# Recurrence over pairs of steps, spectral norms on 63 partitions, last contexts on VectorE and second residuals off TensorE, in a two-layer block

### What is the reference?

```python
x = layernorm(x + causal_attention(x))                 # 16 heads of 8, low-rank keys and values
x = layernorm(x + gelu(x @ U1 @ V1 + b1) @ U2 @ V2 + b2)
A, Bw, C = (W / sigma(W) for W in (W_A, W_B, W_C))     # sigma: 10 power iterations, each norm + 1e-12
xb = einsum('bti,hi->bth', x, Bw)
h_t = h_{t-1} @ A.T + xb_t                             # 512 steps
x = layernorm(x + einsum('bth,oh->bto', hs, C))
x = layernorm(x + (silu(x @ wg.T) * (x @ wu.T)) @ wd.T)    # int weights / 127
```

### What does the change do?

The recurrence steps over pairs of tokens: a state is kept for odd tokens only (two groups of 128 pairs), with weights A B and C A and C B made by three products ("products"). Even tokens get C A times the state before, and C B times their own input ("direct"). Blocks now hold alternate tokens. The 63 squared norms of the three matrices lie on 63 partitions, take one root, are spread by a product and run through one scan on VectorE. GpSimd scales the weights, VectorE copies the last contexts, VectorE adds the residuals of the second stage, the residuals of stages 2 and 3 (counted from 0) stay products, and b2 is added on GpSimd. Four filler products in the score tiles go, one at the start is added. Every engine has a new order.

```diff
-LEVELS = (7, 8, 9, 9)
-POWERS = max(LEVELS) - 1
+LEVELS = (7, 8)
+POWERS = max(LEVELS)
+RESIDUAL_ON_PE = tuple((stage, i) for stage in (2, 3) for i in range(4))
-WARM_START, WARM_FOLD, WARM_HIGH, WARM_MID = 5, 1, 2, 1
-WARM_TILES = (12, 14, 16, 18)
+WARM_START, WARM_FOLD, WARM_HIGH, WARM_MID = 6, 1, 2, 1
+WARM_TILES = ()
...
-            def scale(k):
-                ...
-                nc.gpsimd.tensor_scalar(scales[:, k:k + 1], before, eps_scaled[:, :], nrm[:, k:k + 1], ALU.mult, ALU.add)
+            def roots():
+                nc.gpsimd.tensor_tensor(nrm[:, :], nsq[:, :], halves[0:3 * NORMS, :], ALU.pow)._wait_ge(s_spr, 6)
+            def scale_w(to):
+                nc.gpsimd.tensor_scalar(wn[:, to, :], wabc[:, src, :], rsig[:, m:m + 1], None, ALU.mult)._wait_ge(s_spr, 8)
...
+            def norms():
+                v.tensor_tensor_scan(scales[:, :], eps_scaled[:, 0:1].to_broadcast([3, NORMS]), misc[0:3, 0:NORMS], 1.0, ALU.mult, ALU.add)
+            def copy_last_ctx(half):
+                dve.wait_ge(s_ctxt, QUADS - 1)
+                v.tensor_copy(ctx_sb[:, first:end], bank_ctx[:, first:end])._wait_ge(s_pv, QUADS).then_inc(s_cx, 1)
+            def add_residual(stage, i):
+                v.tensor_tensor(z[:, stage - 1, i, :], BRANCH[stage][i][:, 0:P], before, ALU.add)._wait_ge(s_y[stage], i + 1)
...
+            def products():
+                for to, (left, right) in enumerate(((4, 1), (4, 3), (0, 3))):
+                    last = mm(POWER[:, to * P:(to + 1) * P], wn[:, left, :], wn[:, right, :], start=True, stop=True)
+            def direct(i):
+                mm(BRANCH[2][i][:, 0:P], x_t[:, 1, i, :], products_sb[:, 1, :], start=not in_bank(2, i), stop=False)
             def input(g):
+                mm(STATE[g][:, 0:P], products_sb[:, 0, :], x_t[:, 1, 2 * g, :], start=True, stop=False)
+                mm(STATE[g][:, 0:P], wn[:, 2, :], x_t[:, 1, 2 * g + 1, :], start=False, stop=True)
             def level(k, g):
+                mm(STATE[g][:, 0:P], pw[:, k, 1, :], state(k, g, 1 << k), start=True, stop=True)._wait_ge(s_state[g], k + 1)
...
TensorE's order, the end of the attention:
-            pv(2, 2); s2(35); s2(36); s2(37); ctx_t(2); pv(3, 0); s2(38); s2(39); spectral(7); pv(3, 1);
-            pv(3, 3); pv(3, 2)
-            residual(0, 0)
-            residual(0, 1); residual(0, 2); residual(0, 3); last_ctx_t(0); power(0); last_ctx_t(1); ctx_back(0)
-            power(1); ctx_back(1); branch(0, 0); branch(0, 1); power(2); branch(0, 2); branch(0, 3); power(3)
+            s1(38); s1(39); mask1(38); mask1(39); s2(28); s2(29); pv(2, 0); ctx_t(1); s2(30); s2(31);
+            pv(2, 1); max_t(3, 1); s2(32); s2(33); pv(2, 3); power(1); s2(34); s2(35); pv(2, 2); power(2);
+            s2(36); s2(37); pv(3, 0); s2(38); s2(39); ctx_t(2); pv(3, 1); pv(3, 3); pv(3, 2); power(3);
+            last_ctx_t(0); residual(0, 1); last_ctx_t(1); residual(0, 0); ctx_back(0); residual(0, 2);
+            branch(0, 0); ctx_back(1); branch(0, 1); branch(0, 2); residual(0, 3); power(4); branch(0, 3);
TensorE's order, the recurrence:
-            level(0, 1); transpose(1, 3); input(2); level(2, 0); level(1, 1); input(3); level(0, 2); level(3, 0)
-            level(2, 1); level(0, 3); level(1, 2); level(4, 0); level(3, 1); level(1, 3); level(2, 2); level(5, 0)
-            level(4, 1); level(2, 3); level(3, 2); level(6, 0); level(5, 1); level(3, 3); level(4, 2); branch(2, 0)
-            level(6, 1); level(4, 3); level(5, 2); residual(2, 1); level(7, 1); level(5, 3); level(6, 2)
-            branch(2, 1); level(6, 3); level(7, 2); transpose(2, 0); residual(2, 2); level(7, 3); level(8, 2)
-            gate(0); level(8, 3); branch(2, 2); transpose(2, 1); residual(2, 3); up(0); branch(2, 3); gate(1); up(1)
+            residual(2, 0); level(0, 0); power(6); level(1, 0); transpose(1, 2); transpose(1, 3); level(2, 0);
+            input(1); level(3, 0); power(7); level(0, 1); level(4, 0); level(1, 1); level(5, 0); level(2, 1);
+            level(6, 0); direct(0); level(3, 1); branch(2, 0); branch(2, 1); level(4, 1); level(5, 1); level(6, 1);
+            residual(2, 2); transpose(2, 0); level(7, 1); direct(2); residual(2, 3); transpose(2, 1);
+            branch(2, 2); branch(2, 3); gate(0); up(0); up(1); gate(1); transpose(2, 2); residual(3, 0);
```

More of the change, by code:

```diff
@@ L74 @@
 SELECTED_ROWS = P
-WARM_START, WARM_FOLD, WARM_HIGH, WARM_MID = 5, 1, 2, 1
-WARM_TILES = (12, 14, 16, 18)
+WARM_START, WARM_FOLD, WARM_HIGH, WARM_MID = 6, 1, 2, 1
+WARM_TILES = ()
 SECOND_BANK = ((0, 1), (2, 0))
[L83 to L87, removed]
+MISC = [("spectral", 1), ("spectral", 2), ("max_t", 0, 0), ("spectral", 3), ("spectral", 4), ("spectral", 5),
+        ("max_t", 0, 1), ("spectral", 6), ("max_t", 1, 0), ("max_t", 1, 1), ("spectral", 7), ("max_t", 2, 0),
+        ("spectral", 8), ("max_t", 2, 1), ("ctx_t", 0), ("max_t", 3, 0), ("power", 0), ("ctx_t", 1),
+        ("max_t", 3, 1), ("power", 1), ("power", 2), ("ctx_t", 2), ("power", 3), ("power", 4),
+        ("products", 0), ("power", 5), ("power", 6), ("power", 7)]
 def s1_tile_of(k):
@@ L271, in build_program @@
         s_comb = sem("thirds_combined")
-        s_mhi = [sem(f"max_high_of_pair_{p}_ready") for p in range(PAIRS)]
-        s_mlo = [sem(f"max_low_of_pair_{p}_ready") for p in range(PAIRS)]
+        s_max_parts = [sem(f"max_high_and_low_of_pair_{p}_ready") for p in range(PAIRS)]
         s_maxt = sem("maxima_transposed")
@@ L287, in build_program @@
         s_ct = sem("context_halves_transposed_back")
-        s_ctc = sem("context_halves_copied")
+        s_ctc = [sem(f"context_half_{h}_copied") for h in range(2)]
         s_y = [sem(f"branch_{k}_done") for k in range(4)]
@@ L291, in build_program @@
         s_aggr = [sem(f"norm_{k}_moments_ready") for k in range(4)]
-        s_eps = [sem(f"norm_{k}_variances_ready") for k in range(4)]
-        s_root = [sem(f"norm_{k}_inverse_deviations_ready") for k in range(4)]
-        s_norm = [sem(f"norm_{k}_done") for k in range(4)]
+        s_norm = [[sem(f"norm_{k}_of_tile_{i}_variance_inverse_deviation_and_result_ready") for i in range(BLK)] for k in range(4)]
         s_tp = [sem(f"norm_{k}_transposed") for k in range(3)]
-        s_tc = [sem(f"norm_{k}_transpose_copied") for k in range(3)]
-        s_xb = sem("first_transposes_biased")
+        s_tc = [[sem(f"norm_{k}_transpose_{i}_copied") for i in range(BLK)] for k in range(3)]
+        s_xb = sem("first_norms_biased")
+        s_z = [sem(f"residuals_{k}_added") for k in range(1, 4)]
+        s_prod = sem("products_copied")
+        s_prodd = sem("products_done")
         s_h = sem("hidden_done")
@@ L302, in build_program @@
         s_in = sem("recurrence_inputs_done")
-        s_level = [sem(f"tile_{q}_levels_done") for q in range(4)]
-        s_state = [sem(f"tile_{q}_states_ready") for q in range(4)]
+        s_level = [sem(f"group_{g}_levels_done") for g in range(GROUPS)]
+        s_state = [sem(f"group_{g}_states_ready") for g in range(GROUPS)]
         s_gate = sem("gate_done")
@@ L361, in build_program, with state, tokens, in_bank @@
         HIDDEN, LOW_RANK, POWER = (B[0], B[1]), B[2], B[7]
[L362 to L367, removed]
+        STATE = (B[0], B[2])
+        GATE, UP = (B[0], B[7]), (B[1], B[2])
+        def state(level, g, back=0):
+            first = PAD + g * P - back
             return h_sb[:, level, first:first + P]
+        def tokens(x, i):
+            first = i // 2 * 2 * P + i % 2
+            return x[:, first:first + 2 * P - 1:2]
+        def in_bank(stage, i):
+            return stage == 0 or (stage, i) in RESIDUAL_ON_PE
+        def residuals_added(stage, i):
+            return sum(not in_bank(stage, tile) for tile in range(i + 1))
         block = ctx.enter_context(nc.Block())
@@ L498, in _ @@
[L498 to L502, removed]
@@ L552, in copy_spectral @@
                 elif i == 6:
-                    copy(nsq[:, :], misc[0:3, 0:NORMS]).then_inc(s_spr, 1)
+                    copy(nsq[:, :], misc[0:3 * NORMS, 0:1]).then_inc(s_spr, 1)
                 else:
@@ L589, in copy_ctx @@
                 copy(ctx_sb[:, :], bank_ctx[:, :])._wait_ge(s_pv, n + 1).then_inc(s_cx, 1)
[L591 to L594, removed]
             def gelu_table():
@@ L623, in silu_table, with copy_input, copy_products @@
                 nc.scalar.activation(scratch[:, 1:2], ones[:, 0:1], ACT.Silu)
-            def copy_input(i):
-                copy(state(0, i), STATE[i][:, 0:P])._wait_ge(s_in, i + 1).then_inc(s_state[i], 1)
+            def copy_input(g):
+                copy(state(0, g), STATE[g][:, 0:P])._wait_ge(s_in, g + 1).then_inc(s_state[g], 1)
+            def copy_products():
+                copy(products_sb[:, :, :], POWER[:, 0:3 * P].rearrange("p (i c) -> p i c", i=3))._wait_ge(s_prodd, 1).then_inc(s_prod, 1)
             def silu(i):
@@ L664, in _ @@
                 v.memset(minus_rows[first:first + 2, :], -1.0).then_inc(s_minus, 1)
```

(108 more changed lines are left out.)

301 lines of the change are left out of this document (135 added, 166 removed).

### What does the profiler show before the change?

One profiled execution on the slowest core, in us unless ns is written; L12 is line 12 of the kernel. 1 busy time (PEld: TensorE's weight loads), 2 busy tenths in 40 slices (PEclk: granted clock), 3 DMA queues, 4 the chain that ended last, 5 costly groups with the idle time before them and its releaser, 6 DMA issues.

```text
span 99.9 us, 2428 instructions; the slowest of 8 cores (98.2 to 99.9 us)
## 1 busy us (share of the span) xinstructions
PE 91.5 (92%) x807; PEld 61.2 (61%) x807; DVE 68.2 (68%) x213; ACT 53.3 (53%) x126; POOL 45.0 (45%) x106
## 2 busy tenths in 40 slices
PE   4899989999999999999999777999999999999950
PEld 1352253755767545344354346878879999999940
DVE  3855969997857989998224003896456799876861
ACT  3116655473457858978978496117866710323300
POOL 6400995010895869998987400350233002223230
PEclk9999999999999999999999999999999999999999
DMA  1450375333000000000300000000000000000001
GB/s 13 138 166 24 95 116 67 42 93 150 2 3 8 0 2 5 0 8 1 80 7 0 0 0 0 7 0 0 0 0 7 0 3 0 0 0 7 26 26 53
DMA packets 2787, 2.86 MB, mean 29 GB/s; under 512 B 856, under 2 KB 2232, under 8 KB 2776
## 3 DMA queue, kind: packets, MB, share of 16 engines
q1 hardware_dynamic: 2344, 2.06, 9.3%
q0 software_dynamic: 288, 0.40, 2.0%
q10 hardware_dynamic: 144, 0.26, 0.8%
HBM read 1.64 MB, written 0.26 MB: 19 GB/s over the span
## 4 chain that ended last, share of the span: by engine, by line
PE 60%; POOL 17%; DVE 6%; ACT 5%; issue 5%; DMA 3%; POOLq 1%; ACTq 0%
POOL scales L470 7%; PE bank_s L1196 5%; POOL probs L487 5%; PE bank_s L1157 4%; POOL nrm L459 3%; PE bank_misc L900 3%; DMA w<-w_in 3%; PE bank_s L822 3%; PE bank_s L1206 3%; PE bank_misc L1196 2%; PE bank_s L1113 2%; PE bank_s L958 2%; PE bank_s L1096 2%; PE bank_misc L1142 2%; PE bank_s L832 2%
## 5 line engine op out<-in xcount | busy, mean ns | idle before, releaser
L577 ACT ACTIVATE probs<-bank_s 128x512 f32<-128x512 f32 x40 | 21.7, 597 | 5.3 <-PE bank_s L1011 1.9
L496 POOL TENSOR_TENSOR rstd<-var_eps,minus_half 128x1 f32<-128x1 f32 x16 | 8.8, 551 | 32.3 <-DVE var_eps L755 32.1
L695 DVE TENSOR_REDUCE row_max<-bank_s 128x4 f32<-128x512 f32 x16 | 10.6, 686 | 2.4 <-PE bank_s L980 2.4
L693 DVE TENSOR_REDUCE row_max<-bank_s 128x1 f32<-128x512 f32 x16 | 10.4, 684 | 1.3 <-PE bank_s L980 1.3
L1022 PE MATMUL bank_ctx<-probs,v_aug 128*9 128x512 f32 (+3 forms) x128 | 11.0, 434 | 0.1
L758 DVE TENSOR_SCALAR xn<-bank_s,mv,rstd 128x128 f32<-128x128 f32 x16 | 6.5, 407 | 2.3 <-POOL rstd L496 2.2
L487 POOL TENSOR_SCALAR_AFFINE_SELECT probs<-probs 128x512 f32<-128x512 f32 x12 | 7.5, 632 | 1.3 <-ACT probs L577 1.3
L979 PE MATMUL bank_s<-causal_x,ident_x 64*128 64x256 bf16 (+1 forms) x40 | 7.7, 251 | 0.0
L470 POOL TENSOR_SCALAR scales<-scales,eps_scaled,nrm 3x1 f32<-3x1 f32 x20 | 6.7, 335 | 1.6
L749 DVE BATCH_NORM_STATS2 stats<-bank_s 128x6 f32<-128x128 f32 x16 | 4.7, 296 | 3.5 <-PE bank_s L1106 2.9
L613 ACT ACTIVATE hid<-bank_s,b 128x128 f32<-128x128 f32 x16 | 4.5, 376 | 4.8 <-PE bank_s L1157 4.8
(11 more groups left out here) (210 smaller groups left out, 233.0 us busy)
## 6 DMA issues: line engine op xcount, KB each, us to landing
wi<-wi_in SPq DMA_DIRECT2D x1, 576.0 KB, 4.6
wabc<-wabc_in SPq DMA_DIRECT2D x1, 384.0 KB, 3.4
qk<-parts SPq DMA_DIRECT2D x6, 64.0 KB
qk<-parts POOLq DMA_DIRECT2D x6, 64.0 KB, 4.2
xT<-xT_in ACTq DMA_DIRECT2D x1, 256.0 KB, 3.6
out<-xn SPq DMA_DIRECT2D x4, 64.0 KB, 1.6
qk<-max_rows SPq DMA_DIRECT2D x12, 2.0 KB
w<-w_in SPq DMA_DIRECT2D x1, 80.0 KB, 3.2
```

What stands on the lines that cost most here:

```text
L496: nc.gpsimd.tensor_tensor(rstd[:, stage, i:i + 1], var_eps[:, stage, i:i + 1], minus_half[:, :], ALU.pow)._wait_ge(s_eps[stage], i + 1).th ...
L577: nc.scalar.activation(prob_tile(n, kind, pp, u), bank_s2[:, k % 3, :], ACT.Exp, scale=SCALE)._wait_ge(s_s2, k + 1).then_inc(s_exp, 1)
L693: best = v.tensor_reduce(row_max[:, n, FIRST_MAX + 3, pp, u:u + 1], scores, AX_X, ALU.max)
L695: best = v.tensor_reduce(row_max[:, n, 0:THIRDS + 1, pp, u], scores.rearrange("p (t c) -> p t c", c=P), AX_X, ALU.max)
```

### What were the times without the change?

| what | us |
|---|---|
| median of 3 executions (lowest to highest) | 101.6 (101.48 to 102.4) |
| profiled execution, its own time | 101.42 |
| its span on the slowest core (all cores 98.2 to 99.9) | 99.9 |
| busy: TensorE / VectorE / ScalarE / GpSimd | 91.5 / 68.2 / 53.3 / 45.0 |

### What was predicted before the run?

TensorE was taken to bound the part behind the attention, though little of its saved products was counted. The sum: 101.5 - 1.9 - 0.5 - 0.5 + 0.6, about 99.2 us, range 96.9 to 101.3.

### Faster or slower?

Slower: a run takes 1.5% more time than it did.

The changed kernel takes 103.16 us (103.05 to 103.34), the kernel before 101.56 us in the same comparison (101.48 to 102.4): ratio 1.015, 95% interval 1.008 to 1.022. It is slower by about 1.5%; 99.2 us had been forecast. The profiled execution took 103.05 us, with a span of 101.5 us on its slowest core, core 2. Times are medians; of the ten executions of the last experiment one, with two cores at 0.83 of the clock, took 111.11 us and is left out of its ratio.

A forecast was written before the change was run, and what follows sets the result against it.

The forecast's parts named there:

- The step that failed: In the attention, the four removed fillers were to about pay for the powers moved in, leaving its length about unchanged.
- the strongest way to slower: Eleven levels each queue 0.3 us behind VectorE norms; powers lengthen attention 1.3 us: 103 us; chance of over 1% slower 0.13.
- Last contexts: End of the attention: copying the last contexts on VectorE and scaling weights on GpSimd returns about 1.9 us.
- Recurrence and second MLP: Chain of levels takes some 10.5 us, hardly less than before; first gate moves behind the recurrence, adding 0.6 us.
- Powers in the attention: Computing the first powers within the attention returns perhaps 0.5 us, since TensorE is full there too.
- The wait for the spectral norms: In the attention, TensorE idled 0.57 us for the product with dsig; the shorter spectral chain returns 0.5 us.

The follow-up runs named there:

- the last experiment: The changed kernel with the old attention order and its fillers, and also the first four powers put back behind the attention: 101.42 us against 101.41, ratio 1.000.

### Why was the prediction wrong?

**The main cause.** The changed kernel is slower because TensorE ran at half its clock for about 7 to 13.5 us of the attention, on every core; in the profiled execution of the kernel before, six of the eight cores kept full clock there and the other two lost it briefly. The profiled attention took 49.45 us and not 45.43. Two kinds of measurement show that the clock is the price. When the four filler products (products of zeros whose result nothing reads, put before score tiles) were taken from the kernel before and nothing else, it took 105.66 us in place of 101.39; within one execution the attention took 44.8 us on the cores that kept the clock and 50.0 to 50.5 on those that ran about 13.5 us at half clock, all of them in the same program. And with the old attention order and its fillers put back into the changed kernel, the mean clock of the cores rose from between 0.93 and 0.96 to between 0.97 and 1.00, and the time fell from 103.16 to 101.79 us. The Trainium skill ("TensorE: Matmul & The Clock Gate", Part 1) says that the clock has two levels, 1.2 and 2.4 GHz, that the lower one is the default and that activity releases it; the granted clock in the traces is 1.00 or 0.50, with values between only in stretches in which it changes.

It takes both, fillers and order. Four fillers hold the clock in the old order; without them two to four of eight cores lose it for long. In the new order the same four do not hold it on any core (102.71 us), and thirteen hold it on two of eight at most (109.17 us). Before the fall the new order had brought the 128 x 128 products of the spectral chain forward: the last of them ran at 23.9 to 24.8 us on core 2, against 28.5 to 29.4 us on core 0 before. Whether that is what weakens the order was not isolated.

**The step that failed: the attention was taken to last as long as before, since "the removed fillers about pay for" the powers moved into it.** I read the four fillers as work alone. As work the balance nearly held: they cost the kernel before 0.6 us (attention of 45.4 us with them, 44.8 without, at full clock), and the powers lengthen an attention at full clock by 0.8. What the sum put at nothing, without a reason, was the clock: every term was worked out at full clock, and neither the removal of the fillers nor the new order had a price for its fall. In place of a difference of about nothing the attention took 4.0 us more on core 2.

The measured 103.16 us lies close to the 103 us that I had named as the strongest way to slower, but that is luck. Its mechanism, levels queueing behind norms on VectorE, did not come: a level took 0.87 us, and the recurrence fell to 10.5 us. Its two terms, eleven times 0.3 us and 1.3 us for the powers, would also have added up to 103.8 us and not 103.

**Last contexts.** Predicted: 1.9 us back, since VectorE copies the last contexts at once where ScalarE copied them behind weight scalings and a table load. Measured: the stretch from the last context product to the first MLP fell from 7.55 to 5.65 us, but part of that is powers of the recurrence's matrix: four stood in it before and two do now. With four in it again, and the old attention order, it is 6.03, so the copy and the scalings off ScalarE gave about 1.5 us.

**Recurrence and second MLP.** Predicted: some 10.5 us for the chain of levels, each of which waits for the one before, hardly less than the old recurrence took, and 0.6 us lost behind it to a gate of the second MLP that moves there. The size was right, 10.52; but from the same marks the old one took 12.41, as its last product with C came late, between the gates. So 1.89 us were gained there, and 1.54 lost in the second MLP, which now has all its gates behind the recurrence: together a gain of 0.35 where I had a loss of 0.6.

**Powers in the attention.** Predicted: perhaps 0.5 us back from computing the first powers among the scores. Measured at full clock, in the old attention order: putting them back behind the last contexts shortened the attention by 0.79 us and lengthened what follows by 0.54. They cost more among the scores than they save.

**The wait for the spectral norms.** Predicted: 0.5 us back, as TensorE would no longer idle for the product that spreads the results of the norms. It idled 0.57 us there, and no longer does in the changed kernel; what this is worth was not isolated.

**The end.** Not predicted: tile 3 is normalised ahead of tile 2 while the stores go in order, and last norm and store take 4.51 us, not 3.75.

In sum, behind the attention 1.34 us were gained, of 1.8 forecast (1.9 for the contexts, 0.5 for the powers, less 0.6); on core 2 the attention took back three times as much, 4.02 us. The clock is not all that the forecast missed. With the old attention order and its fillers put back, 101.79 us at a clock of 0.97 to 1.00 is still 2.6 more than the forecast, since the attention of that mixture takes 47.14 us, 1.71 more than before. Of these 0.79 are the powers; of the 0.92 that are left 0.6 are idle time of TensorE, most of it a wait of 0.40 us for a copy of contexts on VectorE that the kernel before does not have.

What the new attention order would take at full clock without fillers no run shows, and estimates spread. Two cores of the changed kernel, 47.2 us with 7.0 us at half clock and 49.45 with 13.5, make 0.35 us for each of these, so about 44.8 us with none; the kernel before without its fillers, where 13.5 us at half clock cost 5.2 to 5.7, makes 43.8 to 44.3; the 48.94 us that a core at full clock took with thirteen fillers, less thirteen times 0.22 us, makes 46.1. By these the kernel would take some 97.5 to 99.8 us, and up to 1 us more where a slow core starts its scores as late as 12.8 us. Whether 99.2 would have come out at full clock stays open.

### What carries over to other kernels?

A product that computes nothing may be what holds TensorE's clock, so its price is not only its own time: take one out, or change the order around it, and the first thing to read is the row of the granted clock, on all cores, then the instructions done in a stretch, since the busy share stays at 9 at either clock. Where cores of one execution differ in clock, they price it without any other experiment, if the same stage is compared and not the whole spans, which begin with waits of different length: by spans the fillers seemed free, by the stage they cost 0.6 us. Work moved out of a stage that waits into one that is full gains only what the first stage really gives up, so price both ends, at the same marks.

### What did the runs show of the hardware that was not expected?

The same four fillers hold the clock in one order and not in another, and more of them was no remedy here: with thirteen, at least six cores of eight still fell to half clock in each execution, and the kernel took 109.17 us. Once fallen, the clock stayed down while TensorE counted as busy 6.00 of 6.00 us (34 to 40 us on core 2 of the changed kernel), and came back only near 40 us; in this trace a full busy row did not show that the clock would return soon.
